# First attention layer of a graph network: the running softmax sums of a group of blocks go through one scan on VectorE, and ScalarE copies them to the node bins

### What does this kernel compute?

```python
def _L1_gnn_ref(x, W, a_src, a_tgt, edge_index):       # H, F = 4, 32
    xp = (x @ W).reshape(N, H, F)
    s_src = jnp.einsum('nhf,hf->nh', xp, a_src)
    s_tgt = jnp.einsum('nhf,hf->nh', xp, a_tgt)
    src = edge_index[:, 0]
    tgt = edge_index[:, 1]
    e = _elu(s_src[src] + s_tgt[tgt], ELU_ALPHA)
    m = jax.ops.segment_max(e, tgt, num_segments=N)
...
    ex = jnp.exp(e - m[tgt])
    denom = jax.ops.segment_sum(ex, tgt, num_segments=N)
    alpha = ex / denom[tgt]
    msg = alpha[:, :, None] * xp[src]
    out = jax.ops.segment_sum(msg, tgt, num_segments=N)
    return out.reshape(N, H * F)
```

### Which lines change?

The fade of the running sums and the addition of the new ones are written as one scan over the 16 half blocks of a group, on VectorE: for each of the 132 columns, a row of 1 + 16 values in which the first is the carry from the group before, `state = fade * state + sum`. The fades are laid out for it by ScalarE, which takes the exponential into a 132 x 16 layout with one activation for each head. A fade over a bin boundary is made 0 by an argument of -BIG in place of a product with `keep`. The scaled sums are written by `scale` in the layout of the scan, and the scan follows in the same stage. The stage `add` is gone; ScalarE's new stage `put_runs`, once in a group, copies the 16 running states one after the other to their bins, each copy waiting for the one before.

```diff
@@ -1627,16 +1627,19 @@
         faded = c.sb("fade", [P, 2, 2, 2 * GROUP, H])
         fifth = c.sb("fifth", [P, 1])
         p_t, p_wgt, p_fade = c.ps("t"), c.ps("wgt"), c.ps("fade")
-        fade = p_fade[:, 0:2 * 2 * 2 * GROUP * H].rearrange("p (s o i h) -> p s o i h", s=2, o=2, h=H)
-        kept = p_fade[:, 512 - W:512]
+        fade = p_fade[:, 0:2 * GROUP * H].rearrange("p (i h) -> p h i", h=H)
+        run = c.sb("run", [P, W, 1 + 2 * GROUP])
+        spare, wide = g.H[:].rearrange("p a f -> p (a f)"), W * (1 + 2 * GROUP)
+        stay = spare[:, 0:wide].rearrange("p (c i) -> p c i", i=1 + 2 * GROUP)
+        gone = spare[:, wide:wide + N_HALVES]
         wgt = p_wgt[:, 0:TILES * LANES].rearrange("p (t i h) -> p t i h", t=TILES, h=H)
         p_sum = [c.ps(f"sum{b}") for b in range(2)]
         p_e, p_loc, p_back = c.ps("e"), c.ps("loc"), c.ps("back")
         s_g, s_aim, s_tick = c.sems("g", WIDE), c.sems("aim", RING), c.sem("tick")
         (s_ix, s_init, s_hot_t, s_tgt, s_t, s_low, s_fifth, s_e, s_loc, s_lane, s_laned, s_run, s_top, s_back, s_less,
-         s_wgt, s_msg, s_hot, s_sum, s_kept, s_most, s_arg, s_fade, s_part, s_scaled, s_mul, s_acc, s_gap, s_shown) = (
+         s_wgt, s_msg, s_hot, s_sum, s_kept, s_most, s_arg, s_fade, s_part, s_scaled, s_run_to, s_acc, s_gap, s_shown, s_carry) = (
             c.sem(n) for n in ("ix init hot_t tgt t low fifth e loc lane laned run top back less wgt msg hot sum kept "
-                               "most arg fade part scaled mul acc gap shown").split())
+                               "most arg fade part scaled run_to acc gap shown carry").split())
         block = c.block()
         flat = [rows[:, b] for b in range(WIDE)]
         io = (g.rec_d, (0,), index, (flat,), (g.tab1,), s_ix, s_g, s_tick, s_sum)
@@ -1742,17 +1745,34 @@
 
             def keep_sum(k, q, b):
                 act.wait_ge(s_sum, k + 1)
-                ge(act, s_acc, 2 * (k - (WIDE - 1)))
+                ge(act, s_scaled, 2 * q + side(b) - 1)
                 at = b % GROUP * 2
                 act.copy(sums[:, side(b), at:at + 2, :], p_sum[b % 2][:].rearrange("p (h w) -> p h w", h=2)[:, :, 0:ROW]).then_inc(s_kept, 1)
 
             def fade_exp(k, n, b, q):
                 act.wait_ge(s_arg, n + 1)
-                act.activation(faded[:, side(b)], faded[:, side(b)], ACT.Exp).then_inc(s_fade, 1)
+                ge(act, s_run_to, n)
+                act.activation(faded[:, side(b), 1], faded[:, side(b), 1], ACT.Exp)
+                for h in range(H):
+                    ins = act.activation(stay[:, h * (f + 1):(h + 1) * (f + 1), 1:],
+                                         faded[:, side(b), 0, :, h].unsqueeze(1).broadcast_to([P, f + 1, 2 * GROUP]), ACT.Exp)
+                ins.then_inc(s_fade, 1)
+
+            run_bins = halves_of(nc, ACTE, g.bin_d, N_BINS - 1)
+
+            def put_runs(k, n, b, q):
+
+
+                act.wait_ge(s_run_to, n + 1)
+                for i in range(GROUP):
+                    for h, a in run_bins(k - (GROUP - 1) + i, b - (GROUP - 1) + i):
+                        ge(act, s_acc, 2 * GROUP * n + 2 * i + h)
+                        act.copy(g.acc[:, bass.ds(a, 1), 0:W].rearrange("p a w -> p (a w)"),
+                                 run[:, :, 1 + 2 * i + h]).then_inc(s_acc, 1)
 
             pipeline(act, [(0, lay), (4, bring_tgt), (23, keep_sum), (18, measure_gap), (19, make_hot),
                            (8, at_end(bring_local)), (9, at_end(fifth_exp)), (10, at_end(to_lanes)), (13, at_end(weight)),
-                           (25, at_end(fade_exp))], WIDE)
+                           (25, at_end(fade_exp)), (27, at_end(put_runs))], WIDE)
 
         @block.tensor
         def _(pe):
@@ -1807,6 +1827,9 @@
             v.memset(same[:, 0:1], 0.0)
             v.memset(same[:, HALF:HALF + 1], 0.0)
             v.memset(same[:, BLOCK:BLOCK + 1], 0.0)
+            v.tensor_scalar(gone, g.keep[:], BIG, -BIG, ALU.mult, ALU.add)
+            v.memset(stay[:, :, 0:1], 0.0)
+            v.memset(run[:, :, 2 * GROUP:], 0.0)
             v.memset(most[:], 0.0).then_inc(s_init, 1)
             v.memset(fifth[:], math.log(0.2)).then_inc(s_init, 1)
             v.wait_ge(s_init, 2)
@@ -1863,7 +1886,7 @@
 
             def fades(k, n, b, q):
                 v.wait_ge(s_kept, k + 1)
-                ge(v, s_acc, 2 * (k - (WIDE - 1)))
+                ge(v, s_scaled, n - 1)
                 ge(v, s_most, 3 * n)
                 mine, keep = sums[:, side(b), :, W:ROW], g.keep[:, bass.ds(2 * (k - (GROUP - 1)), 2 * GROUP)]
                 for h in range(H):
@@ -1872,41 +1895,31 @@
                 ins.then_inc(s_most, 1)
                 v.wait_ge(s_most, 3 * n + 1)
                 old, new = faded[:, side(b), 0], faded[:, side(b), 1]
-                v.tensor_tensor(old, most[:, 0:2 * GROUP, :], keep.unsqueeze(2).broadcast_to([P, 2 * GROUP, H]), ALU.mult)
+                v.tensor_tensor(old, most[:, 0:2 * GROUP, :], gone[:, bass.ds(2 * (k - (GROUP - 1)), 2 * GROUP)].unsqueeze(2
+                                ).broadcast_to([P, 2 * GROUP, H]), ALU.add)
                 v.tensor_tensor(new, mine, most[:, 1:2 * GROUP + 1, :], ALU.subtract).then_inc(s_most, 1)
                 v.wait_ge(s_most, 3 * n + 2)
                 v.tensor_tensor(old, old, most[:, 1:2 * GROUP + 1, :], ALU.subtract).then_inc(s_arg, 1)
                 v.tensor_copy(most[:, 0:1, :], most[:, 2 * GROUP:2 * GROUP + 1, :]).then_inc(s_most, 1)
 
             def scale(k, n, b, q):
+
                 v.wait_ge(s_fade, n + 1)
-                v.tensor_copy(fade[:, side(b)], faded[:, side(b)]).then_inc(s_shown, 1)
+                ge(v, s_acc, 2 * GROUP * n)
+                v.tensor_copy(fade, faded[:, side(b), 1].rearrange("p i h -> p h i")).then_inc(s_shown, 1)
+                v.tensor_copy(run[:, :, 0:1], run[:, :, 2 * GROUP:]).then_inc(s_carry, 1)
+                v.wait_ge(s_carry, n + 1)
                 v.wait_ge(s_shown, n + 1)
-                part = sums[:, side(b), :, 0:W].rearrange("p i (h f) -> p i h f", h=H)
-                v.tensor_tensor(part, part, fade[:, side(b), 1].unsqueeze(3).broadcast_to([P, 2 * GROUP, H, f + 1]),
-                                ALU.mult).then_inc(s_scaled, 1)
-
-            bins = halves_of(nc, DVE, g.bin_d, N_BINS - 1)
-
-            def add(k, q, b):
-                tick(v, s_tick)
-                both = bins(k, b)
-                if b % GROUP == 0:
-                    v.wait_ge(s_scaled, 2 * q + side(b) + 1)
-                for h, a in both:
-                    i, n = b % GROUP * 2 + h, 2 * k + h
-                    ge(v, s_acc, n)
-                    there = g.acc[:, bass.ds(a, 1), 0:W]
-                    split = there.rearrange("p a (h f) -> p (a h) f", h=H)
-                    v.tensor_tensor(kept.rearrange("p (h f) -> p h f", h=H), split,
-                                    fade[:, side(b), 0, i].unsqueeze(2).broadcast_to([P, H, f + 1]),
-                                    ALU.mult).then_inc(s_mul, 1)
-                    v.wait_ge(s_mul, n + 1)
-                    v.tensor_tensor(there, kept.unsqueeze(1), sums[:, side(b), i, 0:W].unsqueeze(1), ALU.add).then_inc(s_acc, 1)
+                v.tensor_tensor(run[:, :, 1:].rearrange("p (h f) i -> p h f i", h=H),
+                                sums[:, side(b), :, 0:W].rearrange("p i (h f) -> p h f i", h=H),
+                                fade.unsqueeze(2).broadcast_to([P, H, f + 1, 2 * GROUP]), ALU.mult).then_inc(s_scaled, 1)
+                v.wait_ge(s_scaled, n + 1)
+                v.tensor_tensor_scan(run[:].rearrange("p c i -> p (c i)"), spare[:, 0:wide],
+                                     run[:].rearrange("p c i -> p (c i)"), 0.0, ALU.mult, ALU.add).then_inc(s_run_to, 1)
 
             pipeline(v, [(0, make_hot_t), (3, at_end(add_terms)), (4, at_end(elu)), (6, at_end(tops)),
                          (8, at_end(subtract)), (16, message), (19, at_end(fades)),
-                         (20, at_end(scale)), (28, add)], WIDE)
+                         (20, at_end(scale))], WIDE)
 
 
 def attention_sum(nc, g, args):
```

### Where does the old version spend its time?

The page is one execution under the profiler, slowest core; times in us unless marked ns, Lnnn a source line. Parts: engine busy times, 40 slices in busy tenths (PEclk is TensorE's granted clock), DMA queues, the critical chain, the costliest instruction groups (busy, mean ns, idle before and its releaser), DMA issues. The chain is left out here.

```text
span 4594.6 us, 79347 instructions
## 1 busy us (share of the span) xinstructions
PE 3372.6 (73%) x21318; PEld 2835.8 (62%) x21318; DVE 2571.7 (56%) x8714; ACT 1313.5 (29%) x4695; POOL 3222.1 (70%) x3364
## 2 busy tenths in 40 slices
PE   3898988889578888888759988888978444444443
PEld 2565665566478888888648888788864333333333
DVE  6687777766346666666656666666656222222220
ACT  4343444444344544545432221222213000000000
POOL 4777777777477777777437777777751777777776
PEclk8999999999655555555555555555559555555555
DMA  4555555452344444444212223332225222222222
GB/s 93 115 108 102 94 92 92 92 94 43 101 100 107 108 109 106 107 110 105 54 48 65 70 74 80 81 88 61 56 52 228 54 53 53 53 53 53 54 53 61
DMA packets 490327, 381.56 MB, mean 83 GB/s; under 512 B 307264, under 2 KB 442282, under 8 KB 486555
## 3 DMA queue, kind: packets, MB, share of 16 engines
q0 software_dynamic: 106496, 184.24, 18.2%
q1 hardware_dynamic: 323480, 191.72, 16.7%
q10 hardware_dynamic: 59904, 0.45, 0.7%
HBM read 327.54 MB, written 33.83 MB: 79 GB/s over the span
## 5 line engine op out<-in xcount | busy, mean ns | idle before, releaser
L1186 POOL DMA_INDIRECT rel_row<-tab,rel_index x832 | 784.9, 943 | 379.7 <-issue 251.5
L1186 POOL DMA_INDIRECT mlp_row<-tab,mlp_index x832 | 819.6, 985 | 307.7 <-issue 250.3
L1186 POOL DMA_INDIRECT gat_row<-tab,gat_index x832 | 797.9, 959 | 274.5 <-issue 230.9
L1186 POOL DMA_INDIRECT att_row<-tab,att_index x832 | 798.5, 960 | 264.8 <-issue 251.1
L1559 PE MATMUL rel_ps_acc<-rel_row,rel_hot 128*128 128x128 f32 x1664 | 430.8, 441 | 608.1 <-DMA rel_row<-tab,rel_index 608.1
L1559 PEld LDWEIGHTS rel_ps_acc<-rel_row,rel_hot 128*128 128x128 f32 x1664 | 370.5, 328 | 668.3 <-issue 668.3
L1997 PE MATMUL att_ps_sum<-att_row,att_hot 128*128 128x136 f32 x1664 | 445.2, 448 | 107.8 <-DVE acc L1500 104.2
L1799 PE MATMUL gat_ps_sum<-gat_row,gat_hot 128*128 128x136 f32 x1664 | 425.9, 433 | 113.5 <-DVE gat_row L1861 113.3
L1997 PEld LDWEIGHTS att_ps_sum<-att_row,att_hot 128*128 128x128 f32 x1664 | 381.7, 326 | 183.5 <-DVE acc L1500 179.5
L1799 PEld LDWEIGHTS gat_ps_sum<-gat_row,gat_hot 128*128 128x128 f32 x1664 | 373.0, 318 | 128.3 <-issue 123.2
L1769 PEld LDWEIGHTS gat_ps_t<-gat_tgt,gat_hot_t 128*128 128x128 f32 x1664 | 357.9, 315 | 111.6 <-DVE gat_raw L1826 100.2
(11 more groups left out here) (273 smaller groups left out, 5875.3 us busy)
## 6 DMA issues: line engine op xcount, KB each, us to landing
mlp_aim<-in_dst SPq DMA_DIRECT2D x416, 128.0 KB
gat_aim<-in_dst SPq DMA_DIRECT2D x416, 128.0 KB
mlp_row<-in_edge_attr SPq DMA_DIRECT2D x416, 64.0 KB
tab<-n_stage SPq DMA_DIRECT2D x25, 1024.0 KB
mlp_row<-tab,mlp_index POOLq DMA_INDIRECT x832
gat_row<-tab,gat_index POOLq DMA_INDIRECT x832
att_row<-tab,att_index POOLq DMA_INDIRECT x832
rel_row<-tab,rel_index POOLq DMA_INDIRECT x832
```

Source lines behind the costliest of these rows:

```text
L1186: gp.indirect_dma_start(rows[n][b][:, t, :], None, tables[n], bass.IndirectOffsetOnAxis(index[b][:, n, t:t + 1], axis=0)).then_inc(s_g[b], 16)
```

### How long did it take before?

| | |
|---|---|
| time, median of 3 runs | 4592.49 us (4591.97 to 4601.9) |
| the profiled execution | 4596.32 us, span 4594.6 us |
| busy over the span | PE 73%, PEld 62%, DVE 56%, ACT 29%, POOL 70% |
| first gather of the first attention | 1194.9 us |
| last gather issued | 2255.4 us |
| last sum added to a bin | 2326.8 us |
| busy from 1600 to 1800 us (200 us) | PE 172.6, DVE 134.2, ACT 99.6, POOL 151.4 |

### Did it help?

The kernel now needs 2.6% more time.

| | before | after |
|---|---|---|
| time, median of 8 runs each | 4597.55 us | 4716.25 us |
| ratio to before, 95% interval | | 1.026 (1.0248 to 1.0271) |
| span of the profiled execution | 4594.6 us | 4715.2 us |
| last gather of the first attention issued at | 2255.4 us | 2344.7 us |
| last sum in a bin | 2326.8 us | 2440.7 us |

The change makes the kernel slower by 118.7 us. 89 us of it lie before the last gather of the first attention and 25 us between that and the last sum. The remaining 5 us lie behind the last sum (6.7 us in the profiled executions). No run here explains them, and the runs of the kernel before differ among themselves by 10 us.

The account below looks back on a forecast made before the run. GpSimd's gather issue was taken to bound the first attention, and the end of the stage to lie wholly on the path: 4592.5 + 1 (set-up) + 4 (steady part) + 8 (end) = 4605.5 us, range 4584 to 4636.

Parts of the forecast that it names:

- latency: First attention, until the gathers end: what counts for added work is how much later TensorE's sums come; steady part +4 us.
- GpSimd's gather issue bounds the first attention, so the VectorE work taken away lies beside the path: First attention: 832 gathers take about 1040 of 1061 us; removed VectorE work, about 12 us per 40 us group, gains nothing.
- The scan takes about 5 us: VectorE, once a group: 2244 elements in one piece, judged from 1.21 us for a 512-element scan.
- The new set-up costs 1 us: New set-up of the changed kernel: +1 us on the total.
- The delay of the sums is 2 us: TensorE in the first attention: the sum matmul at 1827.83 starts 2 us later, and with it the one at 1836.12.
- The row buffer is wanted about 3 us after the sum ends, so the slack just holds, +4 us: Steady part of the first attention: buffer of the sum at 1836.12 has about 3 us slack; +4 us (0 to +26).
- The end of the stage, +8 us: End of the first attention, wholly on the path: previous group's scan and copies come ahead of last messages and copy-outs; +8 us.

### Why was the prediction wrong?

The kernel got 118.7 us slower (4597.55 to 4716.25 us, ratio 1.026, interval 1.0248 to 1.0271). Forecast were 4605.5 us and a range of 4584 to 4636. The direction was right, but the size was far too small, and one of the two causes was not in the forecast at all: it had latency as the only way in which added work could cost time.

**The main cause.** The first attention runs in 26 groups of 8 blocks. The new scan of 128 x 2244 elements on VectorE, 4.83 us once in each group, runs into two limits of the same height, either of which costs most of the loss alone, and which do not add up:

- It holds up GpSimd. A gather whose issue begins while the scan reads both inputs from SBUF ends 0.75 us behind the scan: 4.4 to 5.4 us in place of 0.94, in 23 of the 26 groups. Put into the kernel before at a point where VectorE idles, such a scan alone cost 101 us (4703.1 us, ratio 1.0218, interval 1.0201 to 1.0235), and nothing when it read one input from PSUM and was cut into six pieces (4605.9 us, ratio 1.0005, interval 0.9993 to 1.0016). What each of the two does was seen in the changed kernel. Cut into six with both inputs in SBUF, the scan stretched gathers by 31 us in all in place of 99, most of them until 0.75 us behind the end of one piece (the kernel before has 11 us); with PSUM as well, no gather beside a piece took over 0.95 us. The Trainium skill, SBUF — State Buffer, section "Who interferes with whom", says that a VectorE instruction with two SBUF inputs contends with a GpSimd instruction that reads SBUF, and that the ports which the two share are an exclusive lock. The traces agree: the gather takes its indices from SBUF and is held to the end of the one instruction. The 0.75 us between the two ends is this trace's.
- It delays the scores. In VectorE's fixed order the wait for the exponentials, the product and the scan stand ahead of the work on the tops of the scores of a later group, and the time from the raw scores to the subtraction of the tops grew from 28.84 to 33.52 us. The sums behind it end later, and they free the row buffers. With the hold removed from the changed kernel (the scan in six pieces, its multiplier read from PSUM) the time stayed at 4718.3 us: the long gathers were gone, and GpSimd waited 98 us for row buffers instead of 10. In the kernel before, a scan in that place without a hold cost about as much (103 us: 4708.3 us, ratio 1.0224, interval 1.0207 to 1.0242).

The profile of the changed kernel shows the first limit only: busy time of GpSimd that grew by 90 us, and no more waits than before. Only taking it away showed the second.

**Step by step.**

- *GpSimd's gather issue bounds the first attention, so the VectorE work taken away lies beside the path.* Right. The adds are gone (VectorE busy 2571.7 to 2513.8 us over the span) and nothing came back for them. But the step was taken to cover added work too, with its only effect through latency, and the length of a gather's issue was taken as fixed at 0.94 us. This is the step that failed first: the bounding instruction itself was made longer by what VectorE did meanwhile, 90 us of busy time in all. The trace of the kernel before showed it already, 1.82 us for a gather beside a 512-element scan.
- *The scan takes about 5 us.* Right, 4.83 us.
- *The new set-up costs 1 us.* Nothing: the first gather came at 1194.5 us, against 1194.9.
- *The delay of the sums is 2 us.* Too small: 4.7 us from raw scores to subtraction. The four exponentials of 528 elements take 4.24 us together, 1.06 us each, where 0.6 was assumed from a 512-element activation of 619 ns, so VectorE waits 2.85 us for them; the product of 2112 elements went from 2.35 to 3.97 us in the new layout, where no change was assumed; and the 16 copies take 8.7 us, where 7 was assumed.
- *The row buffer is wanted about 3 us after the sum ends, so the slack just holds, +4 us.* Wrong in its reading; the steady part took 89 us. The ring has 16 blocks, so the buffer of a block is taken by the block 16 later, and each block has four gathers. In the kernel before, the sum that began at 1836.12 ended at 1838.27, and the first gather into its buffer was issued at 1839.32. That is 1.05 us, not 3. Where GpSimd does wait for a buffer, its gather starts 0.82 us behind the end of the sum, so 0.2 us of slack were left. In 20 of the groups the same gather already waited, most often for 0.1 to 0.2 us. 5.1 us more on VectorE in a group, with no gather stretched, moved the last gather by 83 us over 26 groups, 3.2 us in each.
- *The end of the stage, +8 us.* The mechanism was right and the size wrong: from the last gather to the last sum it took 96.1 us in place of 71.4, so +25 us. The group before the last puts its scan ahead of the last messages and its copies ahead of the last copy-outs, and all added pieces were under-sized in the same way as above. With the scan cut to one column the end took 81.9 us, and with one copy in a group in place of 16 besides, 63.2 us.

The gather of the kernel before that takes the buffer of the sum that ended at 1838.27:

```profile
1839.32 0.95 POOL L1186 DMA_INDIRECT gat_row<-tab,gat_index  x1 [0.30 <-issue]
```

VectorE at the end of the first attention of the changed kernel, and behind the dots ScalarE's copies and TensorE's last sums:

```profile
2393.22 3.96 DVE L1913 TENSOR_TENSOR gat_run<-gat_sums,gat_ps_fade 128x2112 f32<-128x2112 f32 x1
2397.21 4.83 DVE L1917 TENSOR_TENSOR_SCAN gat_run<-H,gat_run 128x2244 f32<-128x2244 f32 x1
2401.96 2.52 DVE L1884 TENSOR_TENSOR gat_row<-gat_row,gat_ps_wgt 128x528 f32<-128x528 f32 x4
...
2402.75 4.20 ACT L1770 COPY acc<-gat_run 128x132 f32 x8 [7.28 <-DVE gat_run L1917]
2407.23 4.20 ACT L1770 COPY acc<-gat_run 128x132 f32 x8 [0.27 <-ACT acc L1770]
...
2411.77 4.00 PE L1819 MATMUL gat_ps_sum<-gat_row,gat_hot 128*128 128x136 f32 x16 [5.02 <-ACT gat_sums L1750]
```

The last four weightings wait for product and scan of the group before, and the last two sums wait 5.02 us for a copy-out that stands behind its 16 copies. Only then can the last group's own fades, product, scan and copies begin.

ScalarE's copies were the third limit, and lower: with the scan cut to one of its 132 columns they still left the kernel at 4662.1 us (ratio 1.0139, interval 1.0122 to 1.0156), and with one copy in a group in place of 16 besides, which leaves most of the bins' sums out as well, it came to 4593.7 us (ratio 0.9977, interval 0.9968 to 0.9987).

What stays open: whether the change could pay with its scan at another place and an input in PSUM, and whether cutting the scan, with both inputs in SBUF, would be enough where VectorE idles. Neither kernel was tried.

### What carries over to other kernels?

Where one engine's issue bounds a stage, ask of every instruction added elsewhere whether it can make that issue longer, and look for one long issue in the trace before (here 1.82 us among 0.94 us) and for what ran beside it. A long scan on VectorE beside indirect gathers belongs where VectorE idles, and in short pieces with one input in PSUM: the one kernel in which it was free had all three. The place was needed (4708.3 us without it), and one of the other two at least (4703.1 us without both). When a suspect is removed and the time stands still, compare busy and idle time of the bounding engine: 88 us that turn from busy to idle are a second limit behind the first.

### What did the runs show of the hardware that was not expected?

- An indirect gather issued by GpSimd during a scan of VectorE with both inputs in SBUF takes until 0.75 us behind the scan's end (1824.17 against 1823.42 us). With one input in PSUM, and the scan in six pieces, none of the 93 gathers that began beside a piece took over 0.95 us. With six pieces in SBUF most gathers were held to the end of one piece only, 1.35 us in place of 0.94.
- A gather that had to wait for a row buffer started 0.82 us behind the end of TensorE's sum, in 65 of 66 such waits of one run.
- The long product with one input in PSUM (3.97 us) stretched no gather.
- The order of the elements costs: a product of 2112 elements took 2.35 us written in the order of its rows and 3.97 us transposed into rows of 17, and an exponential of 528 elements, spread from 16 into 33 x 16, took 1.13 us (they overlap; four took 4.24) where an activation of 512 took 0.62. Which side of the access costs it was not tried.
